# The causal mask of a chunked scan moved into the decay-log product, and five queue orders laid out anew

**Profiler page.** The page is one execution under the profiler, slowest core; times in us unless marked ns, Lnnn a source line. Parts: engine busy times, 40 slices in busy tenths (PEclk is TensorE's granted clock), DMA queues, the critical chain, the costliest instruction groups (busy, mean ns, idle before and its releaser), DMA issues.

```text
span 3046.5 us, 47442 instructions
## 1 busy us (share of the span) xinstructions
PE 2802.9 (92%) x14440; PEld 2192.5 (72%) x14440; DVE 1895.2 (62%) x3662; ACT 1483.4 (49%) x2472; POOL 1076.6 (35%) x873
## 2 busy tenths in 40 slices
PE   7999999999959969999999999999999999999998
PEld 5777777777748756777777777777777777777776
DVE  3655565556544237666766766766766766767686
ACT  2433344334435227456556456456456456456453
POOL 1111111111000013554554554554554554554553
PEclk9999999999979969999999999999999999999998
DMA  3100001100012113222222222222222122122221
GB/s 118 56 25 31 31 28 31 31 28 26 17 45 72 31 58 116 64 68 71 63 68 77 56 68 71 63 68 72 62 68 80 53 68 81 53 68 80 61 77 42
DMA packets 111924, 178.76 MB, mean 59 GB/s; under 512 B 25296, under 2 KB 37312, under 8 KB 111616
## 3 DMA queue, kind: packets, MB, share of 16 engines
q1 hardware_dynamic: 111728, 176.31, 19.9%
HBM read 164.98 MB, written 11.27 MB: 58 GB/s over the span
## 4 chain that ended last, share of the span: by engine, by line
PE 39%; issue 10%; DVE 6%; POOL 6%; ACT 1%; SPq 0%; DMA 0%; DVEq 0%; POOLq 0%; ACTq 0%
PE scan_ps_a L87 6%; PE scan_ps_a L89 6%; PE scan_ps_a L88 6%; PE scan_ps_r L2287 4%; PE scan_ps_out L87 3%; PE scan_ps_out L88 3%; PE scan_ps_out L89 3%; POOL scan_w_lo L1449 2%; PE scan_ps_r L2299 2%; PE scan_ps_r L2310 2%; PE scan_ps_l L2273 2%; DVE scan_cv L1877 1%; PE scan_ps_l L2274 1%; DVE scan_dec L1920 1%; POOL scan_y L1479 1%
## 5 line engine op out<-in xcount | busy, mean ns | idle before, releaser
L1449 POOL TENSOR_TENSOR scan_w_lo<-scan_w_raw,scan_w_hi 128x512 fp32r<-128x512 f32 x288 | 403.7, 1411 | 533.1 <-ACT scan_w_hi L1585 533.1
L87 PE MATMUL scan_ps_a<-all_xnT_hi,scan_w_hi 128*128 128x512 f32 x1152 | 481.2, 418 | 16.2 <-issue 13.7
L89 PE MATMUL scan_ps_a<-all_xnT_hi,scan_w_lo 128*128 128x512 f32 x1152 | 453.6, 394 | 0.0
L88 PE MATMUL scan_ps_a<-all_xnT_lo,scan_w_hi 128*128 128x512 f32 x1152 | 453.1, 393 | 0.0
L1877 DVE SCALAR_TENSOR_TENSOR scan_cv<-scan_ps_a,scan_conv,scan_cv 128x511 f32<-128x511 f32 (+2 forms) x480 | 358.6, 747 | 144.8 <-ACT scan_cv L1614 133.5
L1920 DVE TENSOR_TENSOR scan_dec<-scan_dec,scan_cbm 128x512 f32<-128x512 f32 x256 | 277.1, 1114 | 26.6 <-ACT scan_dec L1662 26.5
L87 PE MATMUL scan_ps_out<-scan_wo_hi,scan_yg_hi 128*128 128x512 f32 x512 | 216.7, 423 | 63.7 <-DVE scan_yg_lo L1977 62.4
L87 PEld LDWEIGHTS scan_ps_a<-all_xnT_hi,scan_w_hi 128*128 128x128 f32 x1152 | 218.2, 189 | 76.5 <-issue 27.0
L519 ACT ACTIVATE attn_prob<-attn_prob,attn_row_min 128x128 f32<-128x128 f32 (+3 forms) x256 | 144.2, 563 | 259.5 <-DVE attn_row_min L617 256.2
L89 PEld LDWEIGHTS scan_ps_a<-all_xnT_hi,scan_w_lo 128*128 128x128 f32 x1152 | 218.2, 189 | 48.3
L88 PEld LDWEIGHTS scan_ps_a<-all_xnT_lo,scan_w_hi 128*128 128x128 f32 x1152 | 218.5, 190 | 45.0 <-issue 3.8
(11 more groups left out here) (307 smaller groups left out, 6546.3 us busy)
## 6 DMA issues: line engine op xcount, KB each, us to landing
scan_w_raw<-in_m_w_in SPq DMA_DIRECT2D x289, 256.0 KB, 2.7
scan_ecs<-ecs_scratch SPq DMA_DIRECT2D x96, 256.0 KB, 3.9
scan_wo_raw<-in_m_w_out SPq DMA_DIRECT2D x64, 256.0 KB, 2.9
attn_wq_raw<-in_w_qk SPq DMA_DIRECT2D x40, 256.0 KB, 2.8
attn_wo_raw<-in_w_o SPq DMA_DIRECT2D x32, 256.0 KB, 2.8
all_acc<-in_w_gate_up SPq DMA_DIRECT2D x24, 256.0 KB, 2.7
val_scratch<-attn_prob SPq DMA_DIRECT2D x16, 256.0 KB, 2.3
attn_val<-val_scratch SPq DMA_DIRECT2D x16, 256.0 KB, 2.6
```

The source lines that it names most:

```text
L87: pe.matmul(out, l_hi, r_hi, start=start, stop=False)
L88: pe.matmul(out, l_hi, r_lo, start=False, stop=False)
L89: return pe.matmul(out, l_lo, r_hi, start=False, stop=stop)
L1449: pool.tensor_tensor(w_lo[n % RING][:, :, :], w_raw[n % RAW][:, :, :], f32(w_hi[n % RING][:, :, :]), ALU.subtract).then_inc(w_lo_done, 1)
```

**Old kernel.**

| what | value |
|---|---|
| median of 3 runs | 3054.32 us |
| the profiled execution: time, span | 3048.25 us, 3046.5 us |
| TensorE busy over the span | 2802.9 us (92%) |
| VectorE, ScalarE, GpSimd busy | 62%, 49%, 35% |
| mean granted TensorE clock | 0.965 |
| one late round, 1796 to 1915 us of 119: TensorE busy, clock | 112.35 us, 0.97 |
| the same round: VectorE, ScalarE, GpSimd busy | 76.20, 66.07, 59.52 us |
| TensorE waiting for `yg_low` before `proj_out`, 1000 to 2900 us | 60.7 us in 15 waits, longest 5.5 us |
| a 25 KB load (`scan_conv`), median from issue to landing | 2.2 us |
| 12 matmuls of one `proj`, first start 1796.57, next unit's start 1799.30 | 2.73 us |
| 16 matmuls of one `y_diag`, first start 1784.21, next unit's start 1785.23 | 1.02 us |

**Task.**

```python
dA = jnp.swapaxes(dtc, 2, 3) * A[None, None, :, None]
cs = jnp.cumsum(dA, axis=-1)
seg = cs[..., :, None] - cs[..., None, :]
tri = jnp.tril(jnp.ones((L, L), dtype=bool))
Lmat = jnp.where(tri, jnp.exp(seg), 0.0)
xdt = xc * dtc[..., None]
scores = jnp.einsum('bclhn,bcshn->bchls', Cc, Bc) * Lmat
Ydiag = jnp.einsum('bchls,bcshp->bclhp', scores, xdt)
```

**Change tried.** The causal mask was a second matmul into the same bank for each part of the logs: the identity times a 128x512 matrix of 0 and -1e30. It goes. Instead 63 otherwise zero or new rows of the two operands of the first matmul hold a step pattern, whose products add up to -1e30 or below wherever source is behind target. 63 rows mask only 64 positions, so a part is no longer 4 heads by 128 target tokens but 8 heads by the first 64 (an output of 64 partitions, the rest being zeroed once) or by the last 64 target tokens (128 partitions). `y_diag` of 8 heads waits for both its parts. `load_cs` is cut in the same way, into 8 DMAs instead of 4. The lists of calls of all five queues are written anew, and some units use other PSUM banks.

```diff
@@ -969,7 +969,9 @@
     return main, ag, np.ascontiguousarray(b.T)
 
 
-SEL_ROWS = 64 + 3 * GHM
+SUB = CHUNK // 2
+MASK_ROWS = [*range(3, 64), 64 + 3 * GHM, 64 + 3 * GHM + 1]
+SEL_ROWS = 64 + 3 * GHM + 2
 NPAR_K = 3
 BIG = 1e30
 
...
@@ mamba_groups_phase @@
-        CS_LOADS = 4
+        CS_LOADS = 8
...
+        def dec_part(q):
+
+            high, cols = (CHUNK, slice(SUB, CHUNK)) if q % 2 else (SUB, slice(0, SUB))
+            return dec[0:high, q // 2 * (GHM // 2):(q // 2 + 1) * (GHM // 2), cols], high, cols
...
@@ load_cs @@
                         sp.wait_ge(l_done, upto(i, NL, u, n * NQ))
-                        sp.dma_start(m.cs_r[0:3, :].rearrange("k (h l) -> k h l", h=GHM),
-                                     m.cs_dram[group, :, u % BATCH * QT + n].rearrange("a h k l -> (a k) h l"))\
-                          .then_inc(cs_loaded, 16)
+                        for f in range(2):
+                            at = slice(f * SUB, (f + 1) * SUB)
+                            sp.dma_start(m.cs_r[0:3, f * GHM * SUB:(f + 1) * GHM * SUB].rearrange("k (h l) -> k h l", h=GHM),
+                                         m.cs_dram[group, :, u % BATCH * QT + n, :, at].rearrange("a h k l -> (a k) h l"))\
+                              .then_inc(cs_loaded, 16)
                         for k in range(3):
-                            sp.dma_start(m.cs_l[64 + k * GHM:64 + (k + 1) * GHM, :],
-                                         m.cs_dram[group, :, u % BATCH * QT + n, k].rearrange("a h l -> (a h) l"))\
-                              .then_inc(cs_loaded, 16)
+                            rows = m.cs_l[64 + k * GHM:64 + (k + 1) * GHM, :]
+                            for dst, at in ((slice(0, CHUNK), slice(0, CHUNK)), (slice(CHUNK, CHUNK + SUB), slice(0, SUB))):
+                                sp.dma_start(rows[:, dst], m.cs_dram[group, :, u % BATCH * QT + n, k, at]
+                                             .rearrange("a h l -> (a h) l")).then_inc(cs_loaded, 16)
...
@@ SP order, one round of the loop @@
-                    load_w(b, 14); load_conv(b + 1); load_cs(b, 1); load_wo(b, 2); load_w(b, 15); load_wo(b, 3)
-                    load_w(b, 16); load_w(b, 17); load_cs(b, 2); load_w(b + 1, 0); load_wo(b, 4); load_wo(b, 5)
-                    load_wo(b, 6); load_cs(b, 3); load_ecs(b, 2); load_w(b + 1, 1); load_w(b + 1, 2); load_wo(b, 7)
-                    load_w(b + 1, 3); load_cs(b + 1, 0); load_ecs(b, 3); load_wo(b + 1, 0); load_w(b + 1, 4)
-                    load_par(b + 1); load_w(b + 1, 5); load_w(b + 1, 6); load_w(b + 1, 7); load_w(b + 1, 8)
-                    load_w(b + 1, 9); load_w(b + 1, 10); load_wo(b + 1, 1); load_w(b + 1, 11); load_ecs(b + 1, 1)
-                    load_w(b + 1, 12); load_w(b + 1, 13)
+                    load_conv(b + 1); load_w(b, 14); load_wo(b, 2); load_cs(b, 1); load_w(b, 15); load_w(b, 16)
+                    load_wo(b, 3); load_cs(b, 2); load_wo(b, 4); load_w(b, 17); load_wo(b, 5); load_w(b + 1, 0)
+                    load_cs(b, 3); load_wo(b, 6); load_wo(b, 7); load_ecs(b, 2); load_w(b + 1, 1); load_w(b + 1, 2)
+                    load_w(b + 1, 3); load_ecs(b, 3); load_cs(b + 1, 0); load_w(b + 1, 4); load_w(b + 1, 5)
+                    load_w(b + 1, 6); load_w(b + 1, 7); load_par(b + 1); load_w(b + 1, 8); load_w(b + 1, 9)
...
@@ exps @@
-                        act.activation(dec[:, 4 * q:4 * q + 4, :], ps_l[n % 2][:, :]
-                                       .rearrange("p (h n) -> p h n", h=4), ACT.Exp).then_inc(l_exp, 1)
+                        part, high, cols = dec_part(q)
+                        act.activation(part, ps_l[n % 2][0:high, :].rearrange("p (h n) -> p h n", h=GHM // 2),
+                                       ACT.Exp).then_inc(l_exp, 1)
...
@@ copy_consts @@
-                        dve.tensor_copy(m.mask[:, :], mask_raw)
-                        dve.tensor_copy(m.ident_bf[:, :], g.ident[:, :]).then_inc(sel_done, 1)
+                        dve.wait_ge(sel_loaded, 32)
+                        dve.tensor_copy(m.cs_r[:, :], sel_r[0:SEL_ROWS, :]).then_inc(sel_done, 1)
+                        dve.tensor_copy(m.cs_l[:, :], sel_l[0:SEL_ROWS, :]).then_inc(sel_done, 1)
+                        dve.wait_ge(sel_done, 1)
...
@@ weigh @@
-                        part = dec[:, 4 * q:4 * q + 4, :]
-                        dve.tensor_tensor(part, part, cbm[:, :].rearrange("p (a n) -> p a n", a=1)
-                                          .broadcast_to([P, 4, CHUNK]), ALU.mult).then_inc(m_done, 1)
+                        part, high, cols = dec_part(q)
+                        dve.tensor_tensor(part, part, cbm[0:high, cols].rearrange("p (a n) -> p a n", a=1)
+                                          .broadcast_to([high, GHM // 2, SUB]), ALU.mult).then_inc(m_done, 1)
...
@@ logs @@
-                        pe.matmul(bank[:, :], m.cs_l[:, :], m.cs_r[:, q * 512:(q + 1) * 512], start=True, stop=False)
-                        pe.matmul(bank[:, :], m.ident_bf[:, :], m.mask[:, :], start=False, stop=True)\
-                          .then_inc(l_done, 1)
+                        at = (q % 2 * GHM + q // 2 * (GHM // 2)) * SUB
+                        lhs, high = (m.cs_l[:, 0:CHUNK], CHUNK) if q % 2 else (m.cs_l[:, CHUNK:CHUNK + SUB], SUB)
+                        pe.matmul(bank[0:high, :], lhs, m.cs_r[:, at:at + 512], start=True, stop=True).then_inc(l_done, 1)
...
@@ y_diag @@
-                            if hh % 4 == 0:
-                                pe.wait_ge(m_done, upto(i, NL, u, c * NQ + hh // 4 + 1))
+                            if k == 0:
+                                pe.wait_ge(m_done, upto(i, NL, u, c * NQ + 2 * h + 2))
...
@@ PE order, one round of the loop (the last round, and the orders of DVE, ACT and POOL, are laid out anew in the same way) @@
                     conv_took(b, 8); proj(b, 10, ps_a[0]); xdt_took(b, 5); turn(b, 8, ps_r[0])
                     exp_took(b - 1, 14); logs(b, 0, ps_l[0]); conv_took(b, 9); proj(b, 11, ps_a[1])
-                    exp_took(b - 1, 15); logs(b, 1, ps_l[1]); xdt_took(b, 4); cb_product(b, 0, ps_r[1])
-                    ms_took(b - 1, 3); turn(b, 9, ps_r[2]); exp_took(b, 0); logs(b, 2, ps_l[0])
-                    exp_took(b, 1); logs(b, 3, ps_l[1]); gate_took(b, 0); proj(b, 12, ps_a[0])
-                    xdt_took(b, 6); cb_product(b, 1, ps_r[0]); cbm_took(b, 0); y_diag(b, 0, ps_r[1])
-                    xdt_took(b, 7); y_diag(b, 1, ps_r[2]); exp_took(b, 2); logs(b, 4, ps_l[0])
-                    exp_took(b, 3); logs(b, 5, ps_l[1]); gate_took(b, 1); proj(b, 13, ps_a[1])
+                    exp_took(b - 1, 15); logs(b, 1, ps_l[1]); ms_took(b - 1, 3); turn(b, 9, ps_r[1])
+                    xdt_took(b, 4); cb_product(b, 0, ps_r[2]); exp_took(b, 0); logs(b, 2, ps_l[0])
+                    xdt_took(b, 6); cb_product(b, 1, ps_r[0]); exp_took(b, 1); logs(b, 3, ps_l[1])
+                    gate_took(b, 0); proj(b, 12, ps_a[0]); xdt_took(b, 7); y_diag(b, 0, ps_r[1])
+                    cbm_took(b, 0); y_diag(b, 1, ps_r[2]); exp_took(b, 2); logs(b, 4, ps_l[0])
+                    gate_took(b, 1); proj(b, 13, ps_a[1]); exp_took(b, 3); logs(b, 5, ps_l[1])
                     cbm_took(b, 1); new_state(b, 0, ps_r[0]); exp_took(b, 4); logs(b, 6, ps_l[0])
                     exp_took(b, 5); logs(b, 7, ps_l[1]); y_took(b, 0); new_state(b, 1, ps_r[1])
-                    y_took(b, 1); y_diag(b, 2, ps_r[2]); gate_took(b, 2); proj(b, 14, ps_a[0])
-                    st_took(b, 0); y_diag(b, 3, ps_r[0]); exp_took(b, 6); logs(b, 8, ps_l[0])
-                    st_took(b, 1); cb_product(b, 2, ps_r[1]); y_took(b, 2); y_off(b, 2, ps_r[2])
-                    exp_took(b, 7); logs(b, 9, ps_l[1]); y_took(b, 3); y_off(b, 3, ps_r[0])
-                    exp_took(b, 8); logs(b, 10, ps_l[0]); exp_took(b, 9); logs(b, 11, ps_l[1])
-                    cbm_took(b, 2); new_state(b, 2, ps_r[1]); gate_took(b, 3); proj(b, 15, ps_a[1])
-                    gate_took(b, 4); proj(b, 16, ps_a[0]); yoff_took(b, 2); new_state(b, 3, ps_r[2])
-                    yoff_took(b, 3); y_diag(b, 4, ps_r[0]); gate_took(b, 5); proj(b, 17, ps_a[1])
-                    st_took(b, 2); y_diag(b, 5, ps_r[1]); exp_took(b, 10); logs(b, 12, ps_l[0])
-                    st_took(b, 3); cb_product(b, 3, ps_r[2]); y_took(b, 4); y_off(b, 4, ps_r[0])
-                    exp_took(b, 11); logs(b, 13, ps_l[1]); y_took(b, 5); y_off(b, 5, ps_r[1])
-                    cbm_took(b, 3); new_state(b, 4, ps_r[2]); exp_took(b, 12); logs(b, 14, ps_l[0])
-                    yoff_took(b, 4); new_state(b, 5, ps_r[0]); exp_took(b, 13); logs(b, 15, ps_l[1])
-                    acc_took(b - 1, 3); proj_out(b, 0, ps_out); yoff_took(b, 5); sum_squares(b, 0, ps_r[1])
-                    st_took(b, 4); y_diag(b, 6, ps_r[2]); st_took(b, 5); y_off(b, 6, ps_r[0])
-                    ms_took(b, 0); y_diag(b, 7, ps_r[1]); y_took(b, 6); y_off(b, 7, ps_r[2])
```

(79 more changed lines are left out.)

244 lines of the change are left out of this document (107 added, 137 removed).

**Estimate beforehand.** TensorE was taken to set the pace, busy 112 us of a 119 us round; -3.5 -3 +4 gives -2.5 us a round, -40 us over 16 rounds, forecast 3012 us, range 2965 to 3070 us.

**Effect.** Run time stayed within half a per cent, up by 0.44%.

The changed kernel took 3064.84 us (median of 5 runs, 3061.98 to 3067.20) against 3051.71 us before (5 runs). The ratio is 1.0044, 95% interval 1.0029 to 1.0059: slower by 13 us, where 3012 us was forecast. The profiled execution has a span of 3059.9 us, 13.4 us more than before.

A forecast was written before the change was run, and what follows sets the result against it.

The forecast's parts named there:

- The removed mask products: TensorE in the scan: 256 mask matmuls of 0.22 us each leave its queue, 56 us.
- a warning that a part might return as the wait before the output projection: TensorE before its first output projection: mask matmuls were partly filler there, so part of the 56 us may return as waiting.
- the remaining log product streams the same 512 columns and so costs the same: TensorE: the logs matmul left after the mask matmul goes was expected to keep its cost.
- The other half of the step: Exponential and weighing keep 512 elements a partition, so were expected to cost the same on their engines.
- The reload stall: TensorE after a chunk's last logs, waiting for reloaded decay rows: 0.5, 1 and 2.5 us, some 4 us a round or 60 us.
- perhaps a lower clock: TensorE: the clock may fall behind the reload stalls; no size was given in the sum.
- The new orders: TensorE before its first output projection: an input projection goes ahead, saving 2 to 4 us a round, 30 to 60 us in all.
- -3.5 (mask): Each round of the scan: the gain from the removed mask matmuls on TensorE, 3.5 us.
- -3 (orders): Each round: 3 us gained from the wait before TensorE's first output projection, counted as 2 to 4 us.
- +4 (reload): Each round: some 4 us lost as TensorE waits for decay rows reloaded by eight issues.
- the case on the slower side: Reload stalls delay exponentials and weighings, output-projection wait stays, clock falls: -3.5 +4 +2 a round, 3090 us; slower by over 0.2%: 0.17.
- The term put at nothing: TensorE: the remaining logs matmul was expected to cost the same, so the sum had no term for it.

**Why the prediction was wrong.**

**The main cause.** The change is two changes of opposite sign. The new orders of the five queues alone took the kernel to 2972.9 us, 77 us less than before. The new mask as it was built, put on those orders, costs 92 us and brings it to 3064.8 us. Put on the old orders it costs only 16 us (3065.8 against 3049.9), so most of the 92 arise where the two meet: the stalls for reloaded rows are 4.3 us with the mask alone, 5.1 us with the orders alone, and 56.6 us with both. Two repairs win back the 92 us and more: with the log products of the first half of a chunk made 128 partitions high instead of 64 the changed kernel took 3012.1 us, with the first log products of the third and fourth chunks moved behind a diagonal product, so that TensorE had other work while their rows came, 3002.2 us, and with both 2963.7 us.

**The removed mask products: size right, worth wrong.** I counted 256 products of 0.22 us, 56 us, as gained, with a warning that a part might return as the wait before the output projection. With the log products wide, the new mask gained 9 us in the old orders (3041.4 against 3050.4 us) and about 9 us in the new ones (2963.7 with the reload stalls moved too, against 2972.9 us), the second not clear of noise. In the new orders 42 of the 56 us turned into waits, mostly for the sum of squares on GpSimd and for the state and the scaled inputs on VectorE, and some 12 into a lower clock in the execution that was profiled. In the old orders diagonal products waited 24.7 us for weighed decays where they waited 2.8, and state products 16.7 us for decayed inputs on GpSimd where they had not waited. That the wait for weighed decays comes from 8 heads needing both halves of the chunk before the first of them can be multiplied, where 4 heads could start alone before, is argued, not shown.

**That the remaining log product streams the same 512 columns and so costs the same: this step failed.** 512 columns with an output of 64 partitions, between products with 128, took 0.34 us from start to start against 0.22, and the product before it also lost 0.09. That is 0.21 us for 80 of the 128 narrow products, and 0.11 for the 48 that come first in a chunk, mostly behind a stall: 22 us. The Trainium skill's page "TensorEngine Tiling (Array Packing)", section "Key Properties", says that changing the tiling mode drains TensorE. The trace agrees in kind, with 0.1 us for each change of width; that the two widths are two modes is inferred from this, not shown. It agrees also behind a diagonal product, whose output is 64 high itself: the 16 diagonal products take 1.03 us before a wide log product and 0.92 before a narrow one, in the old orders. The narrow one pays 0.1 us when it ends, the wide one when it begins, so there the narrow width costs nothing. Making all of them 128 high gave back 53 us in the new orders, with some 30 us of clock in it, and 24 us in the old ones. Another part of both is not explained: in every kernel with narrow log products the input projections' products start 232 ns apart, and 229 ns in every kernel without, some 11 us in the scan. The widened operand may also move the tiles behind it in memory, so it is open whether width does this. The other half of the step held: an exponential took 590 ns (594 before), and a weighing 1053 or 1199 ns, 1126 on the average (1115 before).

**The reload stall: size right, effect on the clock too small.** I forecast stalls of 0.5, 1 and 2.5 us a round from eight issues in 3.4 us and 2.2 us to landing, 60 us in all. The issues took 3.55 us and the stalls were 0.4, 1.2 and 2.2 us on the average of 14 rounds, 56.6 us in all. Moving two log products of every round removed 49 us of them and 63 us of time.

**The clock belongs to both.** I had "perhaps a lower clock" and gave it no figure in the sum. In the changed kernel the granted clock in the 3.4 us behind the stall of 1.95 us at 1788.8 us is 0.51, which is the level of 1.2 GHz, and 1.00 in the 8 us before 1788 us, in which TensorE was never idle:

```profile
1780.00:1788.00 8.00, 8.00 (x36) 5.07 (x36) 5.48 (x8) 4.93 (x9) 4.22 (x4) 1.00 0.14 44
1790.70:1794.10 3.40, 3.37 (x20) 2.38 (x21) 0.34 (x2) 1.22 (x2) 0.01 (x1) 0.51 0.54 154
```

Over 1560 us of rounds the mean is 0.98. It is 1.00 with wide products and the stalls still there (55.0 us), 0.99 with the stalls gone and the products narrow, and 1.00 with the old mask in the new orders. Each hundredth is about 15 us. With both repairs it is not better but 0.99, so single profiles do not rank these kernels by clock. The clock of the whole kernel, a median over executions, does: 0.962 for the changed kernel, 0.970 with wide products, 0.971 with the two log products moved, 0.972 with both. So each repair also brings back clock, mostly the same clock, which fits their gains of 53 and 63 us being 101 together and not 116.

**The new orders: direction right, far too small in the rounds, and the tail missed.** I gave them 30 to 60 us, from the wait before the first output projection and the slow products behind it. With the old mask kept they gained 77 us: that wait fell from 62.4 to 10.5 us, and the clock of the rounds went from 0.97 to 1.00. The gain is what is left after a loss that I did not look for: from the third output projection of the last-but-one round to the end the changed kernel needs 192.9 us against 178.0. Behind the last output projection of all TensorE is busy for 13 us more, with 22 us without a product against 14 and a clock of 0.78 against 0.88. The whole of it, from the third output projection of the last-but-one round, took 193.3 us with the new orders alone and 178.8 us with the new mask alone, so the tail belongs to the orders and not to the mask. It was not repaired by a run of its own.

**The sum.** A round was forecast at -3.5 (mask) -3 (orders) +4 (reload), 2.5 us less; from 3054.3 us that gives 3014 us rather than 3012, and the case on the slower side 3094 rather than 3090. In 14 rounds the changed kernel gained nothing at all, 1590.5 us in both; the orders alone took 1509.2 us, 5.8 us less a round. The term put at nothing, the width with its clock, is 53 us or 3.3 us a round, and the mask's 3.5 us were worth about 0.6. My way to the slower side had the right effect, a clock that falls behind stalls, but with the old wait still in place; that wait in fact went.

**What to carry to other kernels.**

A product that leaves the busiest engine is worth its slot only if the engines behind it keep up: here 56 us of slots were worth about 9. Where a rewrite makes the output of small products narrower, price the change of width on both sides of each one, and keep them wide if the extra rows are free or put them beside products of the same width. When orders and work are changed at once, run each half alone before judging either; here one half was worth 77 us and the other hid it, and run alone in the old orders that other half showed 16 of its 92 us.

**What the runs showed of the hardware.**

- A bf16 product of 512 columns and 64 output partitions between products of 128 output partitions costs 0.21 us more than one of 128 output partitions (0.09 before it, 0.12 behind it), nearly as much as the 0.22 us product that it helped to remove. Behind 16 products of 64 output partitions it costs nothing more: 1.23 us for the 17 with a narrow one, 1.25 with a wide one.
- Zero columns of weights are free: the same product 128 high takes 0.22 us.
- In one profiled execution with wide products, stalls of up to 2.4 us, 55.0 us of them over the scan, left the rounds' mean clock at 1.00. With narrow products and the same stalls it was 0.98. Over whole kernels the clock was 0.967 to 0.972 and 0.962 to 0.966. The traces do not say which work counts for the clock, and with wide products and 7.0 us of stalls one profile has 0.99, so this stays open.
- Loads of 12 KB and three times 4 KB took 1.7 us to issue on SyncE. The 12 KB as two of 6, and 2 KB more beside each of the 4 KB, took 3.55 us: 30 KB instead of 24 in eight transfers instead of four. The number of transfers decided, not their bytes.
- Input projections' products of 512 columns started 232 ns apart in the three kernels with narrow log products and 229 ns in the five without, at full clock; the cause is open.
